# An audio tower layer with a mixture of experts: four FFN steps of one row, two first-layer slots in a bank, and new orders on every engine

## The chip, the cores and the metric

One Trainium2 chip, all 8 NeuronCores. The batch of 32 rows is cut into four rows a core; the cores run the same program on their own rows and exchange nothing. The metric is the device time in microseconds of the slowest core.

## The reference

Each row is 250 x 128 (time x features). A convolution of signs, batch norm, an attention layer with relative bias, and a feed-forward layer with the two best of eight experts, both as residuals:

```python
y = conv(sign(x), sign(kernel))          # 3 taps, 128 -> 64 channels: 248 x 64
h = (y + bias - mean) * rsqrt(var + 1e-3) + beta
z = LN(LN(h))                            # the second with gain and bias
q, k, v = split(z @ qkv_w + qkv_b)       # one head, 64 wide
a = softmax(q @ k.T + rel_bias) * scale
h = h + LN(a @ v @ proj_w + proj_b)
x = LN(h)
s, i = top_k(x @ Wg.T + bg, 2); p = softmax(s)
h = h + sum over e of combine[e] * (relu(x @ W1[e].T + b1[e]) @ W2[e].T + b2[e])
```

All eight experts (hidden width 256) are computed for every position and weighted by `combine`, which is zero for six of them. Matmuls are fp32, except the convolution of signs, which is bf16.

## The kernel before

A row's 248 positions are two tiles of 124 partitions (NJ = 2, T = 124). There are no loops at run time: each engine has one list of named calls, written out by hand, and the lists with the table `BANKS` are the schedule. `BANKS` gives every matmul product a name and a place in one of the eight PSUM banks; the k-th product of a bank may start when the (k-1)-th has been drained (`free`, `fills`, `drains`).

For each row b: `sign(b)`, `conv(b)`, `conv_out(b)` (times the batch-norm scale), `shift(b)` (plus its offset), LayerNorm 0 (`stats`, `moments`, `variance` on VectorE, `power` on POOL, `centre_in`, `normalise_in` on VectorE), `z_T(b)`, `keys_values(b)`, `scores(b)`, `exps`, `prob_T`, `attend(b)`, LayerNorm 1 inside `add_attention(b)`, LayerNorm 2, and `x_T(b)`, the transposed input of the FFN. Attention score tiles and prob_T have numbers 2b and 2b+1.

The FFN runs in steps of rows, `STEP_ROWS = (1, 2, 1)`: rows 0; 1 and 2; 3. In a step each of eight slots (a pair of experts by a half of the hidden width) is one call `w1(m)`, m = 8 x step + slot. It makes two products, `w1_2m` and `w1_2m+1` for the two experts, on the two halves of the array's rows, each 248 or 496 columns wide and in a bank of its own (L441). A `relu(n)` of ScalarE (L574) or VectorE (L883) drains each. `w2(i)`, i = 4 x step + pair of experts, is the second layer (L453); `weigh(i)` (L892) adds the bias and multiplies by the combine weights. The last pair of a step is done row by row (`w2_last`, `weigh_last`, L900). POOL adds the products (`add_products`, L632; `add_last`, L639). `out_all(b)` (L479) multiplies the sum by an identity stacked twice, which adds the two experts' halves and transposes; `out_first` (L471) and `out_last` (L489) do so for row 3 in two parts. `finish(b)` (L907) adds the residual, and the row is stored.

The combine weights come from `gate(s)` (L422), nine kinds of small VectorE operations, `gate_exp(s)` on ScalarE and `comb_T(s)` (L430); ScalarE writes them to DRAM, and SP's queue reads them back with four broadcasts a step (`combine_broadcast`, L266).

`warm=n` puts n idle bf16 matmuls of 256 columns (L301) before a call's wait; 24 more open TensorE's list, 62 in all.

Of the kernel before, what the change touches and what calls it, by code (L numbers as in the profile page):

```python
# [5 lines left out]
F32 = mybir.dt.float32  # L6
# [18 lines left out]
STEP_ROWS = (1, 2, 1)  # L25
# [19 lines left out]
    ("inv qkvT kkW conv2 zT0 kv0_0 zT2 kv2_0 pT3 at1 w1_0 w1_14 gate1_0 last0 w1_33 w1_35 w1_43 w1_46 "  # L45
     "w1_45 last3").split(),
    "conv0 vW zT1 kv1_0 pT1 at0 s7 w1_9 gate0_1 w1_12 w1_31 w1_40 gate2_0 w1_24 w1_32 w1_34 w1_42 y10 w1_44".split(),
    "conv1 conv3 kv1_1 s5 kv3_0 pT6 pT7 at3 w1_11 w1_27 w1_37 w1_23".split(),
    "kv0_1 s2 s4 pT2 pT5 at2 gate0_0 w1_13 w1_19 w1_20 y1 w1_38 y9 y8 last2 out2".split(),
    "s0 kv2_1 pT4 s6 xT0 w1_8 w1_3 y0 w1_39 cT2 w1_29".split(),  # L50
    "s1 pT0 w1_7 w1_2 xT2 gate1_1 w1_26 w1_30 w1_41 w1_22 y5 y6 w1_47".split(),
    "s3 zT3 kv3_1 w1_6 xT1 w1_4 w1_10 cT0 w1_21 cT1 y2 w1_17".split(),
    "w1_1 w1_15 w1_5 w1_18 xT3 w1_36 gate2_1 w1_25 w1_16 y4 w1_28 last1 out0 out1 out3".split(),
]
USE = {name: (bank, k + 1) for bank, names in enumerate(BANKS) for k, name in enumerate(names)}
# [17 lines left out]
def audio_tower(nc, x, by_part, by_chan, by_row_in, table_rev, w1T, w2T, out):  # L73
    ctx = ExitStack()
    with ctx:
# [19 lines left out]
        bn_bias, bn_beta, bn_mean, bn_var = (chan[0:C, A_BN + i:A_BN + i + 1] for i in range(4))  # L95
# [59 lines left out]
        o_sb = [sb(f"o{b}", [T, NJ, C]) for b in range(NB)]  # L155
        gt, oh1, oh2, c1, c2, m8 = (
# [29 lines left out]
        s_h = [sem(f"h_ready{b}") for b in range(NB)]  # L186
        s_ctr = [sem(f"ln{i}_centred") for i in range(3)]
# [28 lines left out]
        s_acc = sem("products_added")  # L216
        s_total = sem("last_pair_added")
# [37 lines left out]
        def _(sp):  # L255
# [19 lines left out]
            load_x(1)  # L275
            sp.dma_start(rowp[:], by_row_in.partition_broadcast(128)).then_inc(s_row, 16)
            load_x(2)
# [12 lines left out]
            combine_broadcast(0); combine_broadcast(1); combine_broadcast(2); store(0); store(1); store(2); store(3)  # L290
# [4 lines left out]
        def _(pe):  # L295
# [24 lines left out]
            def inv_rows(warm=0):  # L320
                ps = free("inv", warm)
                pe.wait_ge(s_diag, 1)
                fills(nc.tensor.matmul(ps[0:T, 0:2 * C], ones[:], diag[:], start=True, stop=True), "inv")
# [23 lines left out]
            def conv(b, warm=0):  # L347
                ps = free(f"conv{b}", warm)
                pe.wait_ge(s_kq, 1)
                pe.wait_ge(s_sign[b], 1)  # L350
                for j in range(NJ):
                    for k in range(TAPS):
                        last = nc.tensor.matmul(ps[0:T, j * C:(j + 1) * C], xs[:, b, j * T + k:j * T + k + T],  # L353
                                                kq[:, k, :], start=(k == 0), stop=(k == TAPS - 1))
                fills(last, f"conv{b}")
# [77 lines left out]
            def w1(m, warm=0):  # L433

                s, slot = m // SLOTS, m % SLOTS
                banks = [free(f"w1_{2 * m + e2}", warm if e2 == 0 else 0) for e2 in range(2)]
                pe.wait_ge(s_w1[slot * W1_LOADS // SLOTS], 32)
                for b in ROWS_OF[s]:
                    wait_drained(pe, f"xT{b}")
                for e2 in range(2):  # L440
                    fills(nc.tensor.matmul(banks[e2][:, 0:N[s]], w1_sb[half_rows(e2), slot, :], xT[s][half_rows(e2), :],  # L441
                                           start=True, stop=True), f"w1_{2 * m + e2}")

            def second_layer(name, s, pair, cols, warm):
# [3 lines left out]
                for k in range(2):  # L448
                    slot = 2 * pair + k
                    for e2 in range(2):  # L450
                        wait_drained(pe, f"w1_{2 * (SLOTS * s + slot) + e2}")
# [13 lines left out]
            def out_first(b, warm=0):  # L465
# [3 lines left out]
                pe.wait_ge(s_acc, 2 * s + 2)  # L469
# [4 lines left out]
            def out_all(b, warm=0):  # L474

                ps = free(f"out{b}", warm)
                pe.wait_ge(s_total, b + 1)
# [16 lines left out]
            keep_busy(psum[USE["inv"][0]], 24)  # L494
# [15 lines left out]
        def _(act):  # L510
            one_col = nc.const_aps.tensor(1.0, [128, 1], F32)
# [7 lines left out]
            def inv_rows_out():  # L519
                drain("inv", bn_rows[:], product("inv")[0:T, 0:2 * C])  # L520
# [9 lines left out]
            def z_T_out(b):  # L530
# [3 lines left out]
                drains(nc.scalar.activation(zT[b][:], product(f"zT{b}")[:, 0:T], ACT.Identity, bias=one_col), f"zT{b}")  # L534
# [22 lines left out]
            def x_T_out(b):  # L557
                s = STEP_OF[b]
                drain(f"xT{b}", xT[s][:, row_columns(b)], product(f"xT{b}")[:, 0:SEQ])
# [10 lines left out]
            def relu(n):  # L570
                s, slot, e2 = n // (2 * SLOTS), n // 2 % SLOTS, n % 2
                expert, k = 2 * (slot // 2) + e2, slot % 2
                wait_filled(act, f"w1_{n}")
                drains(nc.scalar.activation(hid[n][:], product(f"w1_{n}")[:, 0:N[s]], ACT.Relu,  # L574
                                            bias=b1_sb[:, 2 * expert + k:2 * expert + k + 1]), f"w1_{n}")


# [5 lines left out]
            inv_rows_out(); qkv_weights_out(); attn_weights_out(); z_T_out(0); z_T_out(1); keys_out(0)  # L583
# [398 lines left out]
```

## Time and profile before

| | us |
|---|---|
| median of 3 runs | 68.89 (68.36 to 68.96) |
| the profiled execution | 68.27 |
| its span, slowest core (page; an answer of the trace rounds to 66.2) | 66.1 |
| spans of all cores | 65.5 to 66.2 |
| TensorE, VectorE, ScalarE, POOL busy | 61.8, 45.1, 29.9, 20.2 |

The span runs from the first to the last instruction of a core; some 2 us of the execution's time lie around it. TensorE's matmuls overlap, so its busy time is no measure of how full the array is; the chain of waits, which counts each stretch of time once, is the better view for it. VectorE and ScalarE operations of the timeline overlap their neighbours a little, too.

### The profile page before, as it was taken

Reading aid. Unit: us, or ns where it says so; the run is one execution under the profiler, and the core shown is the slowest. Engines: PE = TensorE matmul, PEld = TensorE weight load, DVE = VectorE, ACT = ScalarE, POOL = GpSimd, SP = SyncE. Lnnn points to the kernel's source line nnn. Section 1 sums busy time; section 2 is a strip of 40 time slices with the busy share of each in tenths; the row PEclk is TensorE's granted clock in tenths of the full one; section 3 lists DMA queues with packets and bytes.
Section 4 is the critical chain, followed back from the end, with each engine's and each line's share of the span. In section 5 each row is a group of like instructions: output and inputs, shape, how many; then the busy total and the mean of one; then the engine's idle time right before and its main releaser. Section 6 shows DMA issues by size and latency. Waiting matters only on the chain.

```text
span 66.1 us, 1494 instructions; the slowest of 8 cores (65.5 to 66.2 us)
## 1 busy us (share of the span) xinstructions
PE 61.8 (93%) x445; PEld 37.6 (57%) x445; DVE 45.1 (68%) x223; ACT 29.9 (45%) x89; POOL 20.2 (31%) x34
## 2 busy tenths in 40 slices
PE   5999989999999998999999999999998999999940
PEld 4666759766687794867645336542431444656630
DVE  0077498989384789898969983499826738774430
ACT  2500140478998537938764764267241207120000
POOL 2030069774004434444030000042600527066400
PEclk9999999999999999999999999999999999999999
DMA  0678999600000000000000022403991054001203
GB/s 0 172 168 113 255 168 227 191 10 0 10 0 0 5 0 0 0 10 0 0 0 10 0 77 98 142 0 104 266 221 38 0 174 133 0 0 41 46 9 69
DMA packets 4765, 4.55 MB, mean 69 GB/s; under 512 B 1625, under 2 KB 4630, under 8 KB 4758
## 3 DMA queue, kind: packets, MB, share of 16 engines
q1 hardware_dynamic: 4358, 4.20, 26.5%
q10 hardware_dynamic: 400, 0.27, 1.3%
q8 instruction: 4, 0.07, 0.4%
q14 instruction: 3, 0.02, 0.1%
HBM read 4.18 MB, written 0.29 MB: 67 GB/s over the span
## 4 chain that ended last, share of the span: by engine, by line
PE 92%; ACT 2%; issue 1%; DVE 0%
PE bank L441 25%; PE bank L453 23%; PE bank L301 16%; PE bank L400 6%; PE bank L382 4%; PE bank L479 2%; PE bank L371 2%; PE bank L389 2%; PE bank L410 2%; PE bank L353 2%; PE bank L373 1%; PE bank L422 1%; PE bank L430 1%; PE bank L361 1%; PE bank L471 1%
## 5 line engine op out<-in xcount | busy, mean ns | idle before, releaser
L574 ACT ACTIVATE hid<-bank,part 128x248 f32<-128x248 f32 (+1 forms) x30 | 14.8, 530 | 15.5 <-PE bank L441 15.4
L441 PE MATMUL bank<-xT,w_sb 64*128 64x248 f32 (+1 forms) x96 | 17.4, 470 | 0.3 <-issue 0.3
L453 PE MATMUL bank<-hid,w_sb 128*64 128x248 f32 (+1 forms) x104 | 15.8, 431 | 0.0
L301 PE MATMUL bank<-const-bfloat16-1.0 128*128 128x256 bf16 x62 | 11.2, 327 | 1.4 <-PEq L975 0.8
L600 POOL TENSOR_TENSOR rstd<-vin,half 124x2 f32<-124x2 f32 x12 | 8.4, 703 | 12.9 <-DVE vin L737 6.5
L441 PEld LDWEIGHTS bank<-xT,w_sb 64*128 64x128 f32 x96 | 8.0, 185 | 6.9 <-issue 4.1
L883 DVE TENSOR_SCALAR hid<-bank,part 128x248 f32<-128x248 f32 (+1 forms) x18 | 10.1, 570 | 2.4 <-PE bank L441 2.2
L453 PEld LDWEIGHTS bank<-hid,w_sb 128*64 128x64 f32 x104 | 6.5, 136 | 6.7 <-issue 3.8
L301 PEld LDWEIGHTS bank<-const-bfloat16-1.0 128*128 128x128 bf16 x62 | 6.6, 116 | 4.3 <-issue 0.7
L892 DVE SCALAR_TENSOR_TENSOR prod<-bank,part,cbc 128x248 f32<-128x248 f32 (+1 forms) x9 | 5.0, 557 | 3.5 <-PE bank L453 1.8
L632 POOL TENSOR_TENSOR acc<-prod 128x248 f32<-128x248 f32 (+1 forms) x3 | 2.7, 886 | 14.7 <-DVE prod L892 14.7
L549 ACT ACTIVATE prob<-s_sb,smin 124x248 f32<-124x248 f32 x8 | 4.0, 504 | 1.3 <-DVE smin L771 1.3
L400 PE MATMUL bank<-v,pT 124*124 124x128 f32 x32 | 4.4, 282 | 0.0
L400 PEld LDWEIGHTS bank<-v,pT 124*124 124x124 f32 x32 | 3.8, 186 | 0.7 <-ACT pT L517 0.3
L771 DVE CUSTOM_DVE_ANT_0 s_sb<-bank,hankel 124x248 f32<-124x248 f32 x8 | 3.1, 412 | 1.2 <-PE bank L382 1.1
L632 POOL TENSOR_TENSOR acc<-acc,prod 128x248 f32<-128x248 f32 (+1 forms) x3 | 2.7, 898 | 3.1 <-DVE prod L892 3.0
L900 DVE SCALAR_TENSOR_TENSOR prod<-bank,part,cbc 128x248 f32<-128x248 f32 x4 | 1.9, 475 | 1.9 <-PE bank L453 1.9
L619 POOL TENSOR_TENSOR hb<-h,rowp 124x128 f32<-124x128 f32 x4 | 1.9, 486 | 3.9 <-DMA rowp<-in_by_row 3.7
L517 ACT ACTIVATE pT<-bank 124x248 f32<-124x248 f32 x8 | 3.0, 382 | 0.3 <-PE bank L389 0.3
L639 POOL TENSOR_TENSOR total<-acc,prod 128x248 f32<-128x248 f32 x3 | 2.1, 709 | 3.1 <-DVE prod L900 3.0
L724 DVE BATCH_NORM_AGGREGATE mv<-bn 124x2 f32<-124x6 f32 x24 | 2.9, 163 | 0.1
L718 DVE BATCH_NORM_STATS2 bn<-h 124x6 f32<-124x64 f32 x16 | 2.8, 216 | 0.0
(97 smaller groups left out, 78.0 us busy)
## 6 DMA issues: line engine op xcount, KB each, us to landing
cbc<-c_dram SPq DMA_DIRECT2D x8, 124.0 KB, 3.1
cbc<-c_dram SPq DMA_DIRECT2D x4, 248.0 KB, 6.0
w_sb<-in_w1T SPq DMA_DIRECT2D x4, 128.0 KB, 6.0
w_sb<-in_w2T SPq DMA_DIRECT2D x1, 512.0 KB, 6.5
x_in<-in_x SPq DMA_DIRECT2D x4, 125.0 KB, 5.2
out<-o SPq DMA_DIRECT2D x4, 56.0 KB
part<-in_by_part ACTq DMA_DIRECT2D x1, 206.0 KB, 3.3
hankel<-in_table_rev SPq DMA_DIRECT2D x1, 162.8 KB, 6.9
```

Of the source, the lines that this page charges most:

```text
L301: nc.tensor.matmul(ps[:, 0:256], idle[:, 0:128], idle, start=True, stop=True)
L400: last = nc.tensor.matmul(ps[0:T, 2 * j * C:2 * (j + 1) * C], pT[b][:, k, j * T:(j + 1) * T], v[b][:, k, :], start=(k == 0), stop=(k == NJ ...
L441: fills(nc.tensor.matmul(banks[e2][:, 0:N[s]], w1_sb[half_rows(e2), slot, :], xT[s][half_rows(e2), :], start=True, stop=True), f"w1_{2 * m ...
L453: last = nc.tensor.matmul(ps[C * e2:C * e2 + C, 0:cols.stop - cols.start], w2_sb[:, 2 * pair + e2, k, :], hid[2 * (SLOTS * s + slot) + e2] ...
L517: drains(nc.scalar.activation(dst, src, ACT.Copy), name)
L549: nc.scalar.activation(prob[i][:], s_sb[i][:], ACT.Exp, bias=smin[i][:], scale=-1.0, accum_out=rsum[i // NJ][:, i % NJ:i % NJ + 1]).then_i ...
L574: drains(nc.scalar.activation(hid[n][:], product(f"w1_{n}")[:, 0:N[s]], ACT.Relu, bias=b1_sb[:, 2 * expert + k:2 * expert + k + 1]), f"w1_ ...
L600: nc.gpsimd.tensor_tensor(rstd[i][b][:], vin[i][b][:], half[:, 0:NJ], ALU.pow).then_inc(s_pow[i], 1)
L632: nc.gpsimd.tensor_tensor(acc[i][:], one[:], other[:], ALU.add).then_inc(s_acc, 1)
L771: drains(nc.vector.tensor_tensor_reduce(out=s_sb[i][:], in0=product(f"s{i}")[0:T, 0:SEQ], in1=hankel[:, first:first + SEQ][:, ::-1], scale ...
L883: drains(nc.vector.tensor_scalar(hid[n][:], product(f"w1_{n}")[:, 0:N[s]], b1_sb[:, 2 * expert + k:2 * expert + k + 1], 0.0, ALU.add, ALU. ...
L892: drains(nc.vector.scalar_tensor_tensor(prod[i][:], product(f"y{i}")[:, 0:N[s]], b2_sb[:, pair:pair + 1], cbc[s][:, pair, :], ALU.add, ALU ...
```

## The change

- `STEP_ROWS` is (1, 1, 1, 1). A step of one row takes two slots to a bank: `w1(m)` now makes four products of 248 columns (slots m and m+1, two experts) in two banks, and `relu` drains both slots of a bank with two operations. There are 16 calls of `w1`, 32 of `relu` (20 on ScalarE, 12 on VectorE), four gates, four transposes of combine weights, sixteen broadcasts.
- The batch-norm offset goes into the convolution's accumulation as a matmul of `ones` with a diagonal (`shift(b)` on TensorE); the elementwise shifts are gone. `diag_shift` is made for it, and `inv` holds only the scale.
- `centre_in(0 to 2)` and `centre_ffn(0 to 2)` go to ScalarE, each as two operations; they give mean minus value, and the copies of `zT` and `xT` turn the sign back. `sign(2)` moves from POOL to VectorE.
- `out_all(b)` is two transposes by a plain identity, into 256 columns; `finish(0 to 2)` then adds the two halves with two operations, one on the other.
- Of the sums, VectorE takes `add_products` 2, 3, 5, 0, 6, 7 and `add_last(2)`; POOL keeps `add_last(1)`, `add_products` 4 and 1, `add_last(0)`.
- Idle matmuls: 21 and 30. The third row of x is loaded before the row parameters. The lists of TensorE, ScalarE, VectorE and POOL and `BANKS` are new.

```diff
-STEP_ROWS = (1, 2, 1)
+STEP_ROWS = (1, 1, 1, 1)
+def in_bank(step):
+    return 2 if STEP_ROWS[step] == 1 else 1
...
+        def first_layer(s, slot, e2):
+            k = slot % in_bank(s)
+            return f"w1_{2 * (SLOTS * s + slot - k) + e2}", slice(256 * k, 256 * k + N[s])
...
-            combine_broadcast(0); combine_broadcast(1); combine_broadcast(2); store(0); store(1); store(2); store(3)
+            combine_broadcast(0); combine_broadcast(1); combine_broadcast(2); combine_broadcast(3); store(1)
+            store(0); store(2); store(3)
...
+            def shift(b):
+                pe.wait_ge(s_diag, 2)
+                fills(nc.tensor.matmul(product(f"conv{b}")[0:T, 0:NJ * C], ones[:],
+                                       diag_shift[:].rearrange("c j o -> c (j o)"), start=False, stop=True), f"conv{b}")
...
-                for e2 in range(2):
-                    fills(nc.tensor.matmul(banks[e2][:, 0:N[s]], w1_sb[half_rows(e2), slot, :], xT[s][half_rows(e2), :],
-                                           start=True, stop=True), f"w1_{2 * m + e2}")
+                for slot in range(first, first + in_bank(s)):
+                    for e2 in range(2):
+                        name, cols = first_layer(s, slot, e2)
+                        last = nc.tensor.matmul(product(name)[:, cols], w1_sb[half_rows(e2), slot, :],
+                                                xT[s][half_rows(e2), :], start=True, stop=True)
+                        if slot == first + in_bank(s) - 1:
+                            fills(last, name)
...
-                    last = nc.tensor.matmul(ps[0:T, j * C:(j + 1) * C], total[b][:, j * T:(j + 1) * T], id_twice,
-                                            start=(j == 0), stop=(j == NJ - 1))
+                    last = nc.tensor.transpose(ps[0:T, 2 * C * j:2 * C * (j + 1)], total[b][:, j * T:(j + 1) * T], id_sb)
...
-            keep_busy(psum[USE["inv"][0]], 24)
+            keep_busy(psum[USE["conv0"][0]], 21)
...
-            inv_rows(); conv(0); qkv_weights(warm=6); conv(1); attn_weights(warm=2); value_weights()
-            conv(2, warm=8); conv(3, warm=3); z_T(0, warm=3); z_T(1, warm=3); keys_values(0); keys_values(1)
-            scores(0, warm=1); z_T(2); scores(1); keys_values(2, warm=1); prob_T(0); z_T(3); prob_T(1); scores(2)
-            attend(0); keys_values(3); prob_T(2); prob_T(3); prob_T(4); prob_T(5, warm=7); attend(1); scores(3)
-            attend(2); x_T(0, warm=2); prob_T(6); w1(4, warm=2); w1(3); prob_T(7); w1(0); gate(0); attend(3); w1(7)
-            x_T(1); w1(1); w1(6); w1(2); x_T(2); w2(0); w1(5); gate(1); w1(9); comb_T(0); w2_last(0); w1(13); w1(10)
-            x_T(3); w1(15); w2(1); comb_T(1); w1(18); w1(20); w2(2); gate(2); w1(11); w1(12); w1(19); w2(5); w1(8)
-            w2(9); comb_T(2); w1(16); w2(4); w1(17); w2(6); w1(21); w1(14); w1(23); w2(10); w2_last(1); w2(8)
-            w1(22); out_all(0); w2_last(2); out_all(1); w2_last(3); out_first(3); out_all(2); out_last(3)
+            conv(0, warm=2); inv_rows(warm=1); shift(0); qkv_weights(); conv(1, warm=1); shift(1); value_weights()
+            attn_weights(warm=3); conv(2, warm=4); shift(2); z_T(0, warm=9); conv(3); shift(3); z_T(1)
+            keys_values(0); keys_values(1); scores(0); z_T(2); scores(1, warm=1); keys_values(2); prob_T(0, warm=2)
+            z_T(3, warm=1); prob_T(1); prob_T(2, warm=2); attend(0); prob_T(3); scores(2); keys_values(3); attend(1)
+            scores(3); prob_T(4); prob_T(5, warm=1); attend(2); x_T(0, warm=1); prob_T(6, warm=2); prob_T(7)
+            gate(0); w1(0); attend(3); w1(2); w1(4); x_T(1); w1(6); x_T(2); gate(1); w1(8); gate(2); w1(16); w1(18)
+            w2(4); x_T(3); comb_T(0); w2(1); comb_T(1); comb_T(2); gate(3); w1(24); w1(30); w1(28); w1(20); w1(22)
+            w1(14); w1(10); w1(26); w1(12); comb_T(3); w2_last(1); w2(5); w2(6); w2_last(0); w2(9); w2(8)
+            out_all(1); w2(10); w2_last(2); w2(2); w2(0); w2(13); w2(12); w2(14); w2_last(3); out_all(0); out_all(2)
+            out_first(3); out_last(3)
...
+            exps(1); exps(2); prob_T_out(0); prob_T_out(1); exps(3); prob_T_out(2); keys_out(2); z_T_out(3)
+            values_out(2); prob_T_out(3); keys_out(3); exps(4); exps(5); values_out(3); prob_T_out(4); prob_T_out(5)
+            centre_ffn(0); exps(6); exps(7); x_T_out(0); prob_T_out(6); prob_T_out(7); centre_ffn(1); relu(1)
+            gate_exp(0); relu(0); centre_ffn(2); relu(5); relu(9); x_T_out(1); relu(8); x_T_out(2); relu(13)
+            relu(17); relu(16); gate_exp(1); relu(32); gate_exp(2); relu(36); relu(37); x_T_out(3); comb_T_out(0)
+            comb_T_out(1); comb_T_out(2); relu(48); gate_exp(3); relu(61); relu(56); relu(40); relu(44); relu(29)
+            relu(21); relu(53); relu(25); comb_T_out(3)
...
+            gate_parts(0); normalise_ffn(2); combine(0); add_attention(3); relu(12); gate_scores(1); stats(LN_FFN, 3)
...
+            gate_p2(2); gate_parts(1); gate_parts(2); combine(1); combine(2); gate_scores(3); gate_largest(3)
+            gate_indices(3); gate_difference(3); relu(49); gate_one_hot(3); relu(60); relu(57); gate_exp_sum(3)
+            relu(41); gate_p1(3); relu(45); gate_p2(3); relu(28); gate_parts(3); relu(20); combine(3); relu(52)
+            weigh(1); relu(24); weigh_last(1); weigh(4); weigh(5); add_products(2); weigh(6); add_products(3)
+            weigh_last(0); weigh(9); weigh(8); finish(1); weigh(10); add_products(5); weigh_last(2); add_last(2)
+            weigh(2); weigh(0); add_products(0); weigh(13); weigh(12); add_products(6); weigh(14); add_products(7)
+            weigh_last(3); finish(0); finish(2); finish(3)
```

## Rows read from the trace of the kernel before

**Rows 1.** The page: busy time, share of the span and instructions.

```profile
PE 61.8 (93%) x445; PEld 37.6 (57%) x445; DVE 45.1 (68%) x223; ACT 29.9 (45%) x89; POOL 20.2 (31%) x34
```

**Rows 2.** Chain of waits, FFN: shares; then start us, us, what.

```profile
by line: PE bank L441 24.5%; PE bank L453 22.7%; PE bank L301 16.0%; PE bank L400 6.2%; PE bank L382 3.7%; PE bank L389 2.9%; PE bank L479 2.4%; PE bank L371 2.3%; PE bank L410 2.0%; PE bank L353 1.6%; PE bank L373 1.3%; PE bank L422 1.2%; 
...
25.93 1.04 PE bank L441 x8
...
30.11 1.46 PE bank L441 x12
...
31.93 0.99 PE bank L453 x8
...
55.79 2.66 PE bank L453 x24
...
58.45 0.62 PE bank L441 x4
```

**Rows 3.** Chain of waits, its end, and a pair of transposes (L410).

```profile
37.86 0.36 PE bank L410 x2
...
59.07 0.57 PE bank L479 x4
...
61.21 0.99 PE bank L453 x8
62.19 0.58 PE bank L471 x4
...
63.67 0.29 DVE o L907
```

**Rows 4.** Timeline of the front: start us, us, engine, line, operation.

```profile
7.32 0.29 DVE L698 TENSOR_TENSOR h<-bank,bn_rows 124x128 f32<-124x128 f32 x1 [0.65 <-PE bank L353]
...
8.49 0.35 DVE L718 BATCH_NORM_STATS2 bn<-h 124x6 f32<-124x64 f32 x2
...
10.20 1.43 POOL L600 TENSOR_TENSOR rstd<-vin,half 124x2 f32<-124x2 f32 x2
...
12.47 0.27 PE L361 MATMUL bank<-part,z 124*128 124x124 f32 x1
```

**Rows 5.** Chain of waits, two runs of idle matmuls (L301).

```profile
0.76 5.28 PE bank L301 x24
...
12.30 0.33 PE bank L301 x3
```

**Rows 6.** Groups by line and shape: busy us, mean ns.

```profile
L883 DVE TENSOR_SCALAR hid<-bank,part 128x496 f32<-128x496 f32 x7 | 5.1, 728 | 0.5 <-PE bank L441 0.5
L883 DVE TENSOR_SCALAR hid<-bank,part 128x248 f32<-128x248 f32 x11 | 5.1, 468 | 1.8 <-PE bank L441 1.7
...
L760 DVE TENSOR_TENSOR xn<-centred,rstd 124x256 f32<-124x256 f32 x4 | 1.6, 410 | 0.2 <-issue 0.2
...
L574 ACT ACTIVATE hid<-bank,part 128x248 f32<-128x248 f32 x21 | 9.0, 468 | 9.5 <-PE bank L441 9.5
L574 ACT ACTIVATE hid<-bank,part 128x496 f32<-128x496 f32 x9 | 6.1, 675 | 5.7 <-PE bank L441 5.5
```

**Rows 7.** Busy by stretch: PE, PEld, DVE, ACT, POOL, clock, DMA.

```profile
26.00:42.00 16.00, 16.00 (x116) 9.23 (x118) 13.37 (x81) 10.69 (x28) 3.27 (x5) 1.00 0.15 35
42.00:60.00 18.00, 18.00 (x115) 8.06 (x113) 12.77 (x39) 6.24 (x14) 6.16 (x8) 1.00 0.34 86
```

**Rows 8.** Timeline of VectorE, first and last of nine successive rows.

```profile
26.14 0.35 DVE L718 BATCH_NORM_STATS2 bn<-h 124x6 f32<-124x64 f32 x2
...
28.02 0.48 DVE L883 TENSOR_SCALAR hid<-bank,part 128x248 f32<-128x248 f32 x1 [0.31 <-PE bank L441]
28.42 0.24 DVE L724 BATCH_NORM_AGGREGATE mv<-bn 124x2 f32<-124x6 f32 x2
```

**Rows 9.** Broadcasts (cbc): issue ns, and us to landing (min/median/max).

```profile
L266 SPq DMA_DIRECT2D cbc<-c_dram x12: 574/592/1507, 37.1 to 53.4; - x12
...
DMA to landing us min/median/max: 2.9/3.4/5.8
```

More of the change, by code:

```diff
@@ L155, in audio_tower @@
         o_sb = [sb(f"o{b}", [T, NJ, C]) for b in range(NB)]
+        o_half = [sb(f"o_half{b}", [T, NJ, C]) for b in range(ROWS_OF[-1][0])]
         gt, oh1, oh2, c1, c2, m8 = (
@@ L519, in inv_rows_out, with centre, centre_in, centre_ffn @@
             def inv_rows_out():
-                drain("inv", bn_rows[:], product("inv")[0:T, 0:2 * C])
+                drain("inv", inv_row[:], product("inv")[0:T, 0:C])
+            def centre(i, b, src):
+                act.wait_ge(s_ag[i], b + 1)
+                for j in range(NJ):
+                    last = nc.scalar.activation(centred[i // 2][b][:, j, :], src[:, j, :], ACT.Identity, scale=-1.0,
+                                                bias=mv[i][b][:, j, 0:1])
+                last.then_inc(s_ctr[i][b], 1)
+            def centre_in(b):
+                centre(LN_IN, b, h[b])
+            def centre_ffn(b):
+                centre(LN_FFN, b, h2[b])
             def qkv_weights_out():
@@ L570, in relu @@
             def relu(n):
[L571 to L575, printed above, removed]
+                s, first, e2 = n // (2 * SLOTS), n // 2 % SLOTS, n % 2
+                for slot in range(first, first + in_bank(s)):
+                    name, cols = first_layer(s, slot, e2)
+                    unit = 2 * (2 * (slot // 2) + e2) + slot % 2
+                    wait_filled(act, name)
+                    last = nc.scalar.activation(hid[2 * (SLOTS * s + slot) + e2][:], product(name)[:, cols], ACT.Relu,
+                                                bias=b1_sb[:, unit:unit + 1])
+                drains(last, name)
             def store_last(b):
@@ L902, in weigh_last, with add_products @@
                                                       ALU.add, ALU.mult), f"last{b}")
+            def add_products(i):
+                first = PAIRS * (i // 2)
+                if i % 2 == 0:
+                    for pair in range(2):
+                        wait_drained(dve, f"y{first + pair}")
+                    one, other = prod[first], prod[first + 1]
+                else:
+                    dve.wait_ge(s_acc[i - 1], 1)
+                    wait_drained(dve, f"y{first + 2}")
+                    one, other = acc[i - 1], prod[first + 2]
+                nc.vector.tensor_tensor(acc[i][:], one[:], other[:], ALU.add).then_inc(s_acc[i], 1)
@@ L925, in _ @@
-            gate_one_hot(0); relu(12); add_attention(3); gate_difference(0); stats(LN_FFN, 3); relu(14)
-            gate_exp_sum(0); moments(LN_FFN, 3); gate_p1(0); variance(LN_FFN, 3); gate_p2(0); centre_ffn(3)
-            gate_parts(0); gate_scores(1); combine(0); gate_largest(1); normalise_ffn(3); gate_difference(1)
-            relu(19); gate_indices(1); gate_one_hot(1); gate_exp_sum(1); gate_p1(1); relu(27); gate_p2(1)
-            gate_parts(1); relu(21); combine(1); relu(31); relu(37); relu(40); gate_scores(2); weigh(0)
@@ L930, in _ @@
[L930 to L934 removed]
+                if b in ROWS_OF[-1]:
+                    drains(nc.vector.tensor_tensor(o_sb[b][:], product(f"out{b}")[0:T, 0:NJ * C].rearrange(
+                        "p (j d) -> p j d", j=NJ), h2[b], ALU.add), f"out{b}")
+                else:
+                    halves = product(f"out{b}")[0:T, 0:2 * NJ * C].rearrange("p (j i d) -> p j i d", j=NJ, i=2)
+                    nc.vector.tensor_tensor(o_half[b][:], halves[:, :, 0, :], h2[b], ALU.add).then_inc(s_half[b], 1)
+                    dve.wait_ge(s_half[b], 1)
+                    drains(nc.vector.tensor_tensor(o_sb[b][:], halves[:, :, 1, :], o_half[b][:], ALU.add), f"out{b}")
@@ new lines, in _ @@
+            stats(LN_FFN, 1); variance(LN_ATTN, 2); moments(LN_FFN, 1); gate_scores(0); variance(LN_FFN, 1)
+            gate_largest(0); scaled_eps(3); gate_difference(0); gate_indices(0); add_attention(2); gate_one_hot(0)
+            stats(LN_FFN, 2); stats(LN_ATTN, 3); moments(LN_FFN, 2); moments(LN_ATTN, 3); variance(LN_FFN, 2)
+            gate_exp_sum(0); normalise_ffn(1); gate_p1(0); variance(LN_ATTN, 3); gate_p2(0); relu(4); gate_parts(0)
+            normalise_ffn(2); combine(0); add_attention(3); relu(12); gate_scores(1); stats(LN_FFN, 3)
```

206 lines of the change are left out of this document (94 added, 112 removed).

## The prediction

> **What bounds the kernel now.** I read the page's busy shares first: TensorE is busy 93% of the span, VectorE 68%, ScalarE 45% [rows 1]. The chain of waits comes next, and it hardly leaves TensorE: the two FFN lines and the idle matmuls head its shares [rows 2]. So a microsecond off TensorE's queue is worth up to a microsecond, as long as the engines that empty its banks keep up.
>
> In that chain the groups of the two FFN layers are to be read as runs. A first-layer slot of one row costs (1.46 - 0.62)/2 = 0.42 us inside a run, a second-layer product (2.66 - 0.99)/2 = 0.835 us. A run of one costs 0.62 and 0.99: each change between the layers costs about 0.2 and 0.15 us [rows 2]. The chain's shares by line give first-layer pieces (L441) 24.5% of 66.2, 16.2 us, in 15 runs, of which 32 x 0.42 = 13.4 is array work, so 2.8/15 = 0.18 us a run; second-layer pieces (L453) 22.7%, 15.0 us, in 11 runs, of which 16 x 0.835 = 13.4 is work, so 0.15 us a run [rows 2, 3]. The 26 changes cost 4.4 us.
>
> **FFN order.** The change leaves the array work as it is (32 row-slots, 16 row-products) and reorders it: first-layer runs are w1(0); w1(2), w1(4); w1(6); w1(8); w1(16), w1(18); and nine calls in a row, six runs. Second-layer runs are w2(4); w2(1); six products; eight products, four runs. Cost 6 x 0.18 + 4 x 0.15 = 1.7 us, a saving of **2.7 us**. A fourth step adds one transpose of the combine weights (half of a pair's 0.36 [rows 3], 0.2 us) and one more gate group, which I price the same: **+0.4 us**.
>
> **Sums of the experts.** Two out_all groups stand among the last products now, 0.57 us each (one of them is shown) [rows 3]; afterwards one does, with two transposes in place of four matmuls, and a pair of transposes takes 0.36 us [rows 3]. 1.14 - 0.36: **-0.8 us**.
>
> **Tail.** Now 63.96 - (61.21 + 0.99) = 1.76 us lie between the last product and the last finish [rows 3]. Afterwards VectorE has weigh_last(3), 0.47 + 0.1 to get going, then finish(0) and finish(2), each now two dependent operations, 2 x 0.29 plus a 0.07 wait, then finish(3), 0.29: 0.57 + 1.3 + 0.29 = 2.2 us. TensorE's own work there (two pairs of transposes at 0.36 and two groups like the one at 62.19, 0.58: 1.9 at most) hides under it. **+0.45 us**.
>
> **Front.** The batch-norm shift moves from four elementwise operations to four fp32 matmuls of 128 columns; 11 idle matmuls go. Between conv_out(0) at 7.32 and its statistics at 8.49 lie a shift and the bias chain now, and the first LayerNorm power waits on POOL behind a residual and a sign until 10.20 [rows 4]. Afterwards statistics follow conv_out at once, POOL takes the power first, and z0 can be ready near 10.3. But TensorE meets z_T(0) only behind both weight products, conv(1), conv(2), two shifts and 17 idle ones. From shift(0) at about 7.2 that is 17 x 0.11 = 1.9 [rows 5], about 1.9 for the products and convolutions, 0.4 for the shifts and 0.4 for ScalarE's copy of qkvT between them: 11.8, against 12.47 now [rows 4]. keys_values(0) then waits for vW, which VectorE now has behind stats(2). From there on ScalarE carries copies, eight exps and now six centre operations (two halves each); following its list, the lead of 0.6 is used up there and the first w1 comes as now, at 25.9 [rows 2]. What stays is that prob_T(7) and gate(0) are done before the first w1 and not behind it. I take **-0.3 us**. Bounds: the z0 lead passes through whole, -1.5; ScalarE's twelve extra pieces, at the 0.29 that VectorE needs for 128 elements [rows 4] (3.4 us in all), fall on the path for a third, +1.1.
>
> **The engines that empty the banks.** VectorE loses three shifts and six centres (9 x 0.29), seven 496-wide relus and three 496-wide weighs (10 x 0.73, a weigh priced like a relu); it gains 13 relus and six weighs of 248 (19 x 0.47), seven adds (0.41, as a write of 256 elements) [rows 6], three extra halves, one sign and a fourth gate of nine small operations: about -9.9 + 14.4. Its 45.1 us [rows 1] become 49.5. ScalarE: nine wide relus (6.1) out, 19 narrow ones (8.9), centres (3.4), one gate exp and one copy (0.5) in: 29.9 [rows 1] becomes 36.6. POOL loses about 6 us and was never late.
>
> In 26 to 42 us VectorE is already busy 13.4 of 16 us [rows 7], and that is where it gets more. Successive operations overlap there: those from 26.14 to 28.42 have durations that sum to 2.45 us, yet take 28.42 - 26.14 - 0.31 of wait = 1.97, a factor 0.8 [rows 8]. I walked its new list from normalise_ffn(0) (about 24.3) with such intervals: norm(3) done at 36.2, x_T(3) at 36.3, the fourth gate at 38.6, the nine-call run from 38.8. TensorE alone would start that run at 38.4. With full durations the list (16.8 us of them up to gate_scores(3)) gives 41.4 instead. So a stall between 0 and 2.6; nearest the measured overlap: **+0.6 us**. In the nine-call run each engine empties 18 relus at 0.40 start to start, 7.2 us plus 1.4 of gate on VectorE, against TensorE's 7.7; three pairs of banks let it lag. In the product runs VectorE needs 16 weighs and seven adds, about 10 us, against 12 on TensorE.
>
> By the Trainium skill ("VectorE: DVE Perf Modes", The TRN2 errata), VectorE and ScalarE pay a fixed cost per instruction and one should tile to 512 elements or more, which speaks against halving the width. The rows agree in kind: 2 x 468 - 728 = 208 ns on VectorE, 2 x 468 - 675 = 261 ns on ScalarE [rows 6]. If all of ScalarE's share (9 x 0.26 = 2.3) lay on the path, the time forecast below, 66.2, would be 68.5; the sum counts it as hidden under TensorE.
>
> **DMA.** Combine weights of steps 0 to 2 are written together near 38 to 39.5, so SP issues twelve broadcasts in a row, 0.59 us each. If the first write has landed by 40, the eighth starts at 40 + 7 x 0.59 = 44.1 and lands 3.4 us later [rows 9], 47.5, and weigh_last(1) wants it at about 48.2. Hidden, with a microsecond of slack; what it is late beyond that stops the ring of product banks. rowp is issued one load later (0.4 us); its first reader now comes 2 us later.
>
> **Sum**, on the profiled execution's 68.27 us (span 66.1): -2.7 + 0.4 - 0.8 + 0.45 - 0.3 + 0.6 = -2.35, so 65.9. The median of the three runs lies 0.6 above that execution; I add half: **66.2 us**.
>
> **Rivals.** A, *the drains become the bound*: VectorE's and ScalarE's lists don't overlap better than their durations say, so the stall is 2.6 and not 0.6; in the nine-call run VectorE needs 18 x 0.47 + 1.4 = 9.9 against 7.7, of which the three pairs of banks hide all but some 0.4. For: 13.4 of 16 us busy, and 4.4 us more work. Against: the measured factor 0.8 [rows 8], and VectorE idle 5 of 18 us after 42 us [rows 7]. 66.2 + 2.0 + 0.4 = 68.6. The Trainium skill's rule on narrow tiles, above, leads here.
>
> B, *the front shrinks too*: z0's lead passes on (-1.5 for -0.3) and brings x_T(3) ahead of need (no stall): 66.2 - 1.2 - 0.6 = 64.4. Against: exps and copies on ScalarE are in series from 14 us on.
>
> C, *slower, by the clock*: fewer idle matmuls let TensorE fall to its lower level. The granted clock reads 1.00 throughout, yet the first 24 idle matmuls of 256 columns come every 5.28/24 = 0.22 us (1.2 GHz) and three at 12.30 every 0.11 (2.4 GHz) [rows 5]; the first come right from TensorE's start, the second after it has worked for 11 us with short waits. Any microsecond of array work at the lower level costs another one. It decides from about 3 us of such work on; if it fell for the 8 us before the first w1, of which at least half is array work, +4: 70.2. Against: 51 idle matmuls remain where gaps are, and the new order has no gap on TensorE that I find above 1 us.
>
> **Chances.** Forecast (64.9 to 67.9 by itself) 0.62; A 0.15; B 0.10; C 0.13. 1% (0.7 us) is about what a measurement of this kernel can tell from no change. Faster takes the forecast, B and a fifth of A: 0.76; A's rest is within 1%: 0.11; C slower: 0.13. The range leaves out C and half of B: 64.7 to 68.9.
>
> **What would show it.** Right: ten runs of the two FFN lines in the chain where there were 26, together near 28.5 us (31.2 now); x_T(3) by 37 and the nine-call run from 39; 2.2 us from the last product to the last finish. A would show as TensorE idle between 30 and 41 us released by VectorE or ScalarE; B as the first w1 before 25; C as idle matmuls 0.22 us apart after 8 us. The forecast is wrong if ScalarE's centre operations wait for VectorE's moments with relus queued behind them (centre_ffn(2) before relu(5), relu(9) and x_T_out(1)): that I have only as a 0.1 us wait.

## The result

The changed kernel takes **65.47 us** (median of four runs, 64.92 to 67.94) against 68.92 for the kernel before beside it (68.36 to 69.58): a ratio of 0.950 with an interval of 0.939 to 0.961. The forecast was 66.2 with a range of 64.7 to 68.9. In some executions of either kernel one die is slowed for reasons of its own; such executions are left out of the ratios here and of the times below, and where a trace read below is of one, its time is given with it.

The profiled execution took 64.92 us, 3.35 less than the one of before; the sum had said 2.35 less. Its page, slowest core (3), busy time of each engine:

```profile
span 63.1 us, 1633 instructions; the slowest of 8 cores (61.9 to 63.1 us)
...
PE 58.0 (92%) x493; PEld 43.3 (69%) x493; DVE 46.8 (74%) x246; ACT 33.9 (54%) x113; POOL 14.0 (22%) x27
```

VectorE and ScalarE have more to do than before [rows 1], 1.7 and 4.0 us, but less than the forecast 49.5 and 36.6. TensorE is still the engine the time hangs on. Its timeline, same core (start, us, engine, line, operation, and the wait ahead of it):

```profile
25.34 1.09 PE L462 MATMUL bank<-xT,w_sb 64*128 64x248 f32 x8
...
31.07 0.39 PE L440 MATMUL bank<-part,xT 64*124 64x8 f32 x4
...
32.22 0.28 PE L440 MATMUL bank<-part,xT 64*124 64x8 f32 x4
...
35.24 0.43 PE L428 MATMUL bank<-part,xn 124*128 124x124 f32 x2
...
37.01 0.38 PE L440 MATMUL bank<-part,xT 64*124 64x8 f32 x4
37.25 7.78 PE L462 MATMUL bank<-xT,w_sb 64*128 64x248 f32 x72
44.96 0.27 PE L448 MATMUL bank<-part,comb 124*16 124x124 f32 x1
45.16 2.73 PE L476 MATMUL bank<-hid,w_sb 128*64 128x248 f32 x24
48.58 2.73 PE L476 MATMUL bank<-hid,w_sb 128*64 128x248 f32 x24 [0.69 <-DVE prod L927]
51.24 0.44 PE L502 MATMUL bank<-part,total 128*124 128x128 f32 x2
51.61 7.01 PE L476 MATMUL bank<-hid,w_sb 128*64 128x248 f32 x64
58.55 0.66 PE L502 MATMUL bank<-part,total 128*124 128x128 f32 x4
```

Read it from start to start, since a printed duration holds the modelled end of the last matmul. The first call of layer one (L462) comes at 25.34. The same timeline of before has it at 25.86 (the chain of before, which starts a piece a little later, at 25.93 [rows 2]):

```profile
25.86 1.11 PE L441 MATMUL bank<-xT,w_sb 64*128 64x248 f32 x8
...
33.37 0.50 PE L422 MATMUL bank<-part,xT 64*124 64x8 f32 x8
33.73 1.08 PE L441 MATMUL bank<-xT,w_sb 64*128 64x496 f32 x4
```

In the changed kernel the nine calls run as one block of 7.71 us, the eight last products (L476) as one of 6.94. Between 25.34 and 45.16 TensorE has no wait long enough to be shown. One appears behind that: 0.69 us ahead of the fourth product. VectorE's timeline and the chain of waits say where it is from:

```profile
47.28 0.47 DVE L935 SCALAR_TENSOR_TENSOR prod<-bank,part,cbc 128x248 f32<-128x248 f32 x1 [0.83 <-DMA cbc<-c_dram]
47.67 0.85 DVE L927 SCALAR_TENSOR_TENSOR prod<-bank,part,cbc 128x248 f32<-128x248 f32 x2
```

```profile
36.70 1.40 DMA c_dram<-cT
38.12 0.58 SPq L277
...
39.38 1.30 SPq L277
...
42.63 0.59 SPq L277
43.26 4.00 DMA cbc<-c_dram
47.67 0.86 DVE prod L927 x2
48.58 2.73 PE bank L476 x24
```

The path here is a new one: the write of the combine weights, seven issues on SP's queue of 0.64 us each, one of them 1.30, and then the eighth broadcast, 4.00 us from issue to landing. The product of row 1's last pair of experts (weigh_last(1), L935) is the second product to be weighed and needs the eighth broadcast. The other cores show TensorE idle there for 0.5 to 1.7 us.

By stretch (PE, PEld, DVE, ACT and POOL busy, clock, DMA share and rate), as in [rows 7]:

```profile
26.00:42.00 16.00, 16.00 (x145) 12.27 (x143) 14.50 (x101) 14.36 (x45) 3.06 (x5) 1.00 0.10 20
42.00:60.00 18.00, 17.31 (x157) 11.55 (x153) 14.91 (x42) 3.98 (x11) 2.85 (x4) 1.00 0.39 104
```

VectorE and ScalarE are both busy nine tenths of the first stretch, and yet TensorE is busy in 16.00 of 16. The 0.69 us that TensorE lacks in the second is the wait above.

### The profile page after: what moved, and what is told of

It reads as the page before. It is cut to its first block, busy times and chain, and to the rows that moved or that the text cites. A ratio compares the mean times of both kernels' runs of the same rounds, so it can differ in the third digit from the quotient of the medians.

```text
span 63.1 us, 1633 instructions; the slowest of 8 cores (61.9 to 63.1 us)
## 1 busy us (share of the span) xinstructions
PE 58.0 (92%) x493; PEld 43.3 (69%) x493; DVE 46.8 (74%) x246; ACT 33.9 (54%) x113; POOL 14.0 (22%) x27
## 4 chain that ended last, share of the span: by engine, by line
PE 62%; DMA 9%; ACT 8%; SPq 8%; DVE 6%; issue 3%; DVEq 0%
PE bank L313 14%; PE bank L476 13%; SPq L277 8%; PE bank L462 8%; PE bank L418 7%; DMA cbc<-c_dram 6%; ACT hid L615 6%; PE bank L400 4%; DVE prod L927 3%; PE bank L366 3%; PE bank L407 3%; DMA c_dram<-cT 2%; PE bank L389 2%; PE bank L372 2%; PE bank L428 1%
## 5 line engine op out<-in xcount | busy, mean ns | idle before, releaser
L615 ACT ACTIVATE hid<-bank,part 128x248 f32<-128x248 f32 x40 | 16.2, 472 | 0.9 <-PE bank L462 0.8
L476 PE MATMUL bank<-hid,w_sb 128*64 128x248 f32 x128 | 14.6, 378 | 0.7 <-DVE prod L927 0.7
L462 PE MATMUL bank<-xT,w_sb 64*128 64x248 f32 x128 | 14.9, 377 | 0.0
L462 PEld LDWEIGHTS bank<-xT,w_sb 64*128 64x128 f32 x128 | 11.9, 187 | 1.1 <-ACT hid L615 0.2
L476 PEld LDWEIGHTS bank<-hid,w_sb 128*64 128x64 f32 x128 | 8.6, 136 | 5.8 <-DVE prod L927 1.9
L918 DVE TENSOR_SCALAR hid<-bank,part 128x248 f32<-128x248 f32 x24 | 10.1, 466 | 0.2
L927 DVE SCALAR_TENSOR_TENSOR prod<-bank,part,cbc 128x248 f32<-128x248 f32 x12 | 5.6, 470 | 1.6 <-PE bank L476 1.6
L548 ACT ACTIVATE centred<-h,mv 124x64 f32<-124x64 f32 x12 | 3.5, 340 | 0.4 <-DVE mv L754 0.3
L407 PE MATMUL bank<-part,prob 124*124 124x124 f32 x16 | 2.8, 272 | 0.0
L400 PE MATMUL bank<-kk,zT 64*124 64x248 f32 x16 | 2.7, 420 | 0.0
```

The costliest lines, as they stand in the source:

```text
L400: fills(nc.tensor.matmul(banks[j][0:T, 0:SEQ], zT[b][half_rows(j), :], kk[b][half_rows(j), :], start=True, stop=True), f"s{NJ * b + j}")
L407: last = nc.tensor.transpose(ps[0:T, k * T:(k + 1) * T], prob[i][:, k * T:(k + 1) * T], id_sb[0:T, 0:T])
L462: last = nc.tensor.matmul(product(name)[:, cols], w1_sb[half_rows(e2), slot, :], xT[s][half_rows(e2), :], start=True, stop=True)
L476: last = nc.tensor.matmul(ps[C * e2:C * e2 + C, 0:cols.stop - cols.start], w2_sb[:, 2 * pair + e2, k, :], hid[2 * (SLOTS * s + slot) + e2] ...
L615: last = nc.scalar.activation(hid[2 * (SLOTS * s + slot) + e2][:], product(name)[:, cols], ACT.Relu, bias=b1_sb[:, unit:unit + 1])
L918: last = nc.vector.tensor_scalar(hid[2 * (SLOTS * s + slot) + e2][:], product(name)[:, cols], b1_sb[:, unit:unit + 1], 0.0, ALU.add, ALU.max)
```

## The experiments

Eleven runs on three chips: the first four on one, the next three on a second, the last four on a third. Each is the changed kernel with one edit, except the first of the last four, which is the changed kernel itself, and the last two, which build on the new order of broadcasts. Lines stand one later where an edit adds one.

**The order of the broadcasts.** The theory: the eighth broadcast is late only because it is the eighth. The new order is that in which the products need the halves.

```diff
-combine_broadcast(0); combine_broadcast(1); combine_broadcast(2); ...
+combine_broadcast(0, [0]); combine_broadcast(1, [1]); combine_broadcast(1, [0]); combine_broadcast(0, [1])
+combine_broadcast(2); combine_broadcast(3); store(1)
```

> SP issues the eight broadcasts of steps 0 and 1 in the order: step 0 first half, step 1 second half, step 1 first half, step 0 second half. Nothing else changes. In the changed kernel weigh_last(1) waits 0.8 us for the last of these eight to land (47.26) and TensorE stands 0.7 us in its first run of products. Theory D (the broadcasts bound that place): the second half of step 1 is then issued fourth and not eighth, 4 x 0.63 = 2.5 us earlier, the waits go, and the kernel gains what TensorE stood, 0.5 to 0.7 us: about 64.9 against 65.5. Rival V (VectorE's list bounds the product runs, so TensorE's stand only moves): the wait for the DMA goes, but weighs run at VectorE's pace and the end moves by 0.2 us or less.

It ran in 63.89 and 64.18 us, ratio to before 0.927 (0.918 to 0.936). The traced execution took 65.03 us. TensorE on its core 3, where 2.73 + 0.69 + 2.73 stood:

```profile
45.19 5.28 PE L477 MATMUL bank<-hid,w_sb 128*64 128x248 f32 x48
```

The wait is gone on all eight cores, as theory D had it and against rival V. The gain, 64.0 against 65.3 to 65.5 for the changed kernel, which was measured apart from it, is twice what D gave. That is more than the core of the profile shows; every launch is timed by its slowest core, and others waited up to 1.7 us. On one core (2) another wait came up, for step 3's broadcasts:

```profile
45.90 5.21 DMA c_dram<-cT
...
53.05 5.00 DMA cbc<-c_dram
58.08 0.49 DVE prod L928
```

The write of step 3's weights, 7.8 KB, takes 5.21 us where the first write took 1.40. Twelve broadcasts of 124 KB each were issued ahead of it; that they are what slows it is likely, and was not tested apart.

**The price of a change of tiling.** Eight idle matmuls, one ahead of each call in the nine-call block, against eight in one place of it.

```diff
-w1(24); w1(30); w1(28); w1(20); w1(22)
+w1(24); w1(30, warm=1); w1(28, warm=1); w1(20, warm=1); ...
```

> One idle matmul (256 columns, all 128 rows of the array) before each of eight of the nine successive w1 calls. Its own array work is 8 x 0.11 = 0.9 us. Theory R (a change between the half-array first layer and a full-array matmul costs about 0.17 us each way, which is where the gain of the change comes from): 16 changes more, 2.7 us, so the nine-call run of 7.7 us becomes about 11.3. Rival F (changes are free, only array work counts, and the gain came from elsewhere): 8.6 us. Against the kernel with all eight idle matmuls in one place the difference should be 14 x 0.17 = 2.4 us by R, none by F.

```diff
-w1(24); w1(30); w1(28); w1(20); w1(22)
+w1(24); w1(30); w1(28); w1(20); w1(22, warm=8)
```

> The same eight idle matmuls, all before the fifth of the nine w1 calls: two changes and 0.9 us of array work. Theory R: the nine-call run takes 7.7 + 0.9 + 0.3 = 8.9 us; the time rises by that 1.2 less the 0.7 that TensorE stands for the broadcasts afterwards, 0.5 us. Rival F: 8.6 us and 0.2.

TensorE with the idle matmuls spread (first call, first idle matmul, and the transpose behind the block), and then with them in one place:

```profile
37.26 1.09 PE L462 MATMUL bank<-xT,w_sb 64*128 64x248 f32 x8
38.28 0.28 PE L313 MATMUL bank<-const-bfloat16-1.0 128*128 128x256 bf16 x1
...
48.31 0.27 PE L448 MATMUL bank<-part,comb 124*16 124x124 f32 x1
```

```profile
36.62 3.60 PE L462 MATMUL bank<-xT,w_sb 64*128 64x248 f32 x32
40.15 1.07 PE L313 MATMUL bank<-const-bfloat16-1.0 128*128 128x256 bf16 x8
41.15 4.45 PE L462 MATMUL bank<-xT,w_sb 64*128 64x248 f32 x40
45.53 0.27 PE L448 MATMUL bank<-part,comb 124*16 124x124 f32 x1
```

The block takes 48.31 - 37.26 = 11.05 us spread and 45.53 - 36.62 = 8.91 in one place, with the same matmuls in both. There are 16 changes between first-layer matmuls (row-tiled: each uses 64 rows of the array) and full-array ones in the one, and 2 in the other: 2.14/14 = **0.153 us a change**. The idle matmuls are bf16 and the first layer is fp32, so the price could be one of the type. The changed kernel itself (core 3) speaks against that; there idle matmuls stand between fp32 transposes that use nearly the whole array:

```profile
16.20 0.39 PE L313 MATMUL bank<-const-bfloat16-1.0 128*128 128x256 bf16 x2
16.43 0.38 PE L407 MATMUL bank<-part,prob 124*124 124x124 f32 x2
16.65 0.27 PE L313 MATMUL bank<-const-bfloat16-1.0 128*128 128x256 bf16 x1
16.76 0.27 PE L379 MATMUL bank<-part,z 124*128 124x124 f32 x1
```

From start to start an idle matmul takes 0.11 us there, as among its own kind, and nothing is added. So it is the tiling that is paid for. The prediction had 0.15 to 0.18 for a change between the two FFN layers. No edit here tested that pair alone, but sixteen runs fewer saved 2.4 us (below), 0.15 each. The times are 67.21 (0.973, interval 0.965 to 0.980) and 66.18 (0.957, 0.947 to 0.967). They differ by 1.0 and not by 2.1 us: with the block longer, the spread kernel no longer waits for the broadcast, while the other one still does, by up to 1.43 us of TensorE.

**No idle matmuls in the gaps.** The 30 behind the first 21 are taken out.

> The 30 idle matmuls behind the first 21 are left out (the outputs don't depend on them). They hold 30 x 0.11 to 0.22, about 3.5 us of TensorE's queue before the first w1. Rival C of the prediction (fewer idle matmuls let the clock fall) turned to its end: if the level falls in the attention stretch, matmuls of the same shape take twice their time there and the first w1 comes 2 to 4 us late, 67 to 69 in all. If the level holds, the idle matmuls were only filling waits and the time stays within 0.3 us of the changed kernel, or gains up to 1 where they delayed z_T(0) (nine of them stand before it, 1.0 us).

It ran in 66.19 and 66.69 us (0.962, 0.952 to 0.972), about 1 us more than with them (64.92 to 65.61, measured apart from it); the two intervals of the ratios overlap. The traced execution took 67.69 us. Its core 0 by stretch, columns as above:

```profile
9.00:12.00 3.00, 1.98 (x14) 1.62 (x14) 2.59 (x15) 1.15 (x5) 1.62 (x4) 0.50 1.01 243
12.00:15.00 3.00, 3.00 (x22) 2.66 (x23) 1.47 (x8) 1.50 (x8) 1.77 (x3) 0.50 0.06 25
15.00:18.00 3.00, 3.00 (x18) 1.78 (x14) 1.73 (x10) 2.21 (x10) 0.04 (x1) 0.50 0.00 0
18.00:21.00 3.00, 2.65 (x21) 2.29 (x21) 0.59 (x4) 2.63 (x13) 0.00 (x0) 0.93 0.02 5
```

The granted clock is 0.50 (1.2 GHz) for some nine microseconds, though TensorE is busy in all of 12 to 18. All eight cores fall to it, core 2 for three microseconds only. Four score matmuls (L400) take 1.08 to 1.19 us there and 0.69 at 2.4 GHz, and the first call of layer one comes at 26.89; on the mean of the cores it is 26.19, and 24.59 in the changed kernel. So the mechanism of rival C exists, and the idle matmuls in the gaps keep it away. It costs 1.6 us at that call and about 1 us of the time, not 4.

**The finish, the adds, the centres.** Three parts of the change undone, one each. The changed kernel itself did not run on this chip, so these are read from the traces; the times are 66.48 and 66.77, then 66.58, then 65.90 us.

```diff
-last = nc.tensor.transpose(ps[0:T, 2 * C * j:2 * C * (j + 1)], total[b][:, j * T:(j + 1) * T], id_sb)
+last = nc.tensor.matmul(ps[0:T, j * C:(j + 1) * C], total[b][:, j * T:(j + 1) * T], id_twice, ...)
```

> One part undone: out_all is again four matmuls with the identity stacked twice, and finish one operation, for rows 0 to 2. By the prediction's terms (transposes 0.36 against 0.57 for the one group among the products, and a tail longer by 0.45 from the split finish) this costs 0.2 and gives back up to 0.45: the time between the last product and the last finish goes from 2.05 to about 1.75 us, the whole from 65.5 to about 65.2. Rival (TensorE bounds the tail): out_all(0) and out_all(2) before out_first(3) then make it longer, 0.4 us slower than the changed kernel.

With matmuls again, TensorE on core 3:

```profile
50.97 0.65 PE L502 MATMUL bank<-part,total 128*124 128x64 f32 x4
51.55 7.01 PE L476 MATMUL bank<-hid,w_sb 128*64 128x248 f32 x64
58.49 1.08 PE L502 MATMUL bank<-part,total 128*124 128x64 f32 x8
59.40 0.60 PE L494 MATMUL bank<-part,acc 128*124 128x64 f32 x4
59.84 0.60 PE L512 MATMUL bank<-part,prod 128*124 128x64 f32 x4
```

The group between the products takes 0.58 and not 0.37, and the tail, from the last product to VectorE's last finish, 2.27 us and not 2.10 (60.76 - 58.49 against 60.65 - 58.55). The transposes save 0.21 + 0.17 = 0.38 us, and both differences are the same on the other cores. The expectation was wrong and its rival right: it priced the tail by VectorE's operations alone, but the eight matmuls of the two groups (L502) come first, and the last output (L512) is what VectorE waits for then, by 0.57 us.

In the next, adds 2, 3, 5 and 0 are on POOL again.

> add_products 2, 3, 5 and 0 go back from VectorE to POOL (0.71 us each there, 0.35 start to start on VectorE). Theory V (VectorE's list sets the pace of the eight-product run, 0.875 us a product against TensorE's 0.835, and the end): 1.4 us less on VectorE, so that run takes 6.7 us and not 7.0, the wait in front of weigh(12) to weigh(14) goes, and the kernel gains 0.3 us. Rival P (TensorE paces it, VectorE idles in small pieces anyway): no change within 0.1; a loss of 0.2 or more would mean that POOL's slower adds come late for add_last(1) or add_last(2).

```profile
59.10 0.65 PE L502 MATMUL bank<-part,total 128*124 128x128 f32 x4 [0.27 <-DVE prod L927]
```

The eight-product block is 7.01 us as in the changed kernel, so VectorE's adds don't slow it, against theory V: 0.87 us a product is what it costs. The tail is 0.33 us longer (51.83 + 6.94 = 58.77 to 61.20: 2.43), with a wait of 0.27 ahead of the last transposes. The four adds on VectorE are worth that 0.33.

In the last, six of the eight centre operations are on VectorE again.

> The six centre operations go back from ScalarE (two of 0.34 us each) to VectorE (one of 0.29 each). Theory A (between 26 and 42 us both engines are near full, 14.4 and 14.5 of 16 us, and what is added to either comes late by as much): VectorE's three centre_ffn add 0.6 us before x_T(3), ScalarE has 1.5 us less; the nine-call run starts 0.3 to 0.6 us later than 37.25 and the time is 65.6 to 66.0. Rival S (ScalarE alone is the tighter one there, the chain of waits runs over it from 32.5 to 37): the nine-call run and the combine weights of steps 0 to 2 come 0.5 to 1 us earlier, and because the broadcasts bound the products the whole is 0.5 us faster, 65.0.

ScalarE is busy 30.9 us and not 33.9, VectorE 47.4 and not 46.8. The nine-call block starts at 36.59 on the mean of the cores, and at 36.49 in the changed kernel; neither shows a wait of TensorE ahead of it. Both theories fall: where the centres are done makes no difference to the block, as both engines have enough slack there.

**The front, and the best order.** Four kernels on one chip: the changed kernel itself, and three edits.

> The changed kernel itself, so that the kernels beside it have it on the same chip. Both theories: a median of 65.0 to 66.0 us, first product of the first layer at 25.3 us, and VectorE waits 0.6 to 2 us at the last product of row 1 for the eighth broadcast, with TensorE idle 0.5 to 2 us behind it.

It ran in 65.54 us. Its traced execution took 66.86, and on core 5 the wait for the broadcast was followed by slow matmuls:

```profile
48.86 4.42 PE L476 MATMUL bank<-hid,w_sb 128*64 128x248 f32 x24 [2.17 <-DVE prod L927]
```

After 2.17 us of idle time the granted clock is 0.50 from 50 to 52 us and 24 matmuls take 4.42 us for 2.73. Five cores of other kernels here waited 2.0 to 2.6 us without that, so the wait alone doesn't bring it about; what does stays open.

The next has eight more idle matmuls ahead of the first transpose of z: `z_T(0, warm=17)` for `z_T(0, warm=9)`.

> Eight more idle matmuls (0.11 us each, 0.88 us together) ahead of the transpose of z of row 0, which then runs at 12.6 and not 11.7 us. Theory U, as in the prediction (ScalarE and VectorE use up the lead of the front): the first product of the first layer stays within 0.3 us of 25.3, and the time within 0.3 us. Theory P (the front hangs on TensorE from z on): the first product of the first layer comes 0.6 to 0.9 us later, near 26.1, and the time is 0.6 to 0.9 us longer than that of the changed kernel beside it.

On the mean of the eight cores the transpose comes 0.81 us later (11.93 against 11.12) and the first call of layer one 0.53 (25.27 against 24.74). The times are 66.29 and 67.02 us, at least 0.75 more than the one of 65.54. About two thirds of the delay passes through, against theory U and a little short of theory P. The changed kernel's own cores say the same: their transposes of z lie between 10.37 and 11.72 us, and on every one the first call of layer one follows 13.6 us later. So what follows z on TensorE, and not ScalarE's list, sets that call.

The broadcasts in the new order, and ScalarE copies step 3's weights before its last pair of ReLUs:

```diff
-relu(21); relu(53); relu(25); comb_T_out(3)
+relu(21); relu(53); comb_T_out(3); relu(25)
```

> Broadcasts in the order in which the products need them, and step 3's combine weights copied out by ScalarE ahead of its last ReLU pair. With the new order alone the write of step 3 was issued at 45.9 us and landed at 51.1, and one core waited 1.05 us for its broadcasts. Theory I (the write takes its own time from its issue): issued 0.8 us earlier, it lands near 50.3, the wait for step 3's broadcasts falls to 0.3 us or less, and the time is 1.3 to 1.8 us below that of the changed kernel beside it. Theory Q (the write goes through only when the twelve broadcasts ahead of it are done): it lands at 51 as before, the wait stays up to 1 us, and the time is 1.0 to 1.3 us below.

**64.08 us**, 63.97 to 64.33 in four runs, ratio 0.928 (0.921 to 0.935): 1.5 us below the 65.54 of the changed kernel. No core shows a wait of TensorE between 24 and 58 us. The page of the slowest core, the end of the chain:

```profile
37.26 7.63 PE bank L463 x72
45.10 5.22 PE bank L477 x48
...
50.69 5.26 PE bank L477 x48
```

No broadcast is in it any more. Two cores' VectorE still waits 0.4 and 0.5 us for a broadcast of step 2, without delay to TensorE; for step 3's no engine waits. On core 2 the write goes out 0.7 us earlier (45.19 against 45.90) and the last broadcast 1.0 earlier (52.0 against 53.0), as theory I had it. Beside the new order alone (63.89 and 64.18) no time is gained: the one wait it removes was on one core.

In the last, the broadcasts are cut by pair and not by half of the partitions:

```diff
-src = c_dram[s].rearrange("(r e) n -> e r n", e=2)[e2, pairs]
-sp.dma_start(cbc[s][C * e2:C * e2 + C, pairs, :], src.partition_broadcast(C)).then_inc(s_cb[s][i], 16)
+src = c_dram[s].rearrange("(r e) n -> r e n", e=2)[pair]
+sp.dma_start(cbc[s][:, pair, :], src.unsqueeze(1).broadcast_to([2, C, N[s]])).then_inc(s_cb[s][pair], 16)
```

> As the kernel before, but each broadcast brings one pair of experts to all 128 partitions, with a semaphore of its own, in the very order of the products: as many transfers of the same 124 KB, but the first product that waits needs one of them and not two, the second one and not four. Theory I: no product waits for a broadcast before step 3's; 0 to 0.4 us less than the kernel with halves. Theory Q: the wait at step 3 (1 us at most) is what is left, and it is not shorter: the same time as with halves.

It ran in 92.06 to 92.65 us, a ratio of 1.34 (1.324 to 1.349). From the page, GB/s in 40 slices and a part of the chain:

```profile
GB/s 13 243 86 231 218 151 11 0 4 0 0 0 7 0 4 0 7 11 11 48 50 44 46 48 48 48 48 46 46 49 53 47 46 47 48 46 70 46 4 81
...
43.05 2.56 SPq L274
45.65 2.76 SPq L274
```

The same 124 KB in pieces of the same 992 bytes now flow at 48 GB/s and not at 70 to 230, and each issue holds SP for about 2.6 us where it was 0.6. 124 KB in 2.65 us is 48 GB/s, so each issue seems to wait for a transfer ahead of it. The sixteen issues take 40 us, the products wait for them, and the granted clock falls to 0.61 to 0.71 between 50 and 80 us. Both theories missed. The DMA engines are busy 0.14 to 0.15 of that time, which suggests that the transfers go to a few of the sixteen; it was not tested.

## Why the prediction came out as it did

The direction, the mechanism of the largest term and the time hold: 65.47 lies 0.7 us below 66.2. That the time is so close is in part luck, since several terms missed and two of the misses offset each other. The steps, measured from start to start on the slowest cores (1 before, 3 after):

- **FFN order, -2.7.** Ten runs, as said. In core 3's timeline they add up to 28.8 us for the forecast 28.5, so the term is -2.4. The price of a change is confirmed alone, at 0.153 us. The start of the nine-call block was forecast at 38.8 and came at 37.25.
- **Extra transpose and gate, +0.4.** This step failed: it is 0. The last gate and the last transpose of combine weights do take 0.24 and 0.20 us. But the two-row step's gate had held eight matmuls (0.36 us, 33.37 to 33.73 above), and the two gates in its place take 0.23 and 0.14 (31.07 to 31.30, 32.22 to 32.36), so the four gates together cost what the three did. The four transposes cost 0.1 us more than the three did, and the transposes of x, one of which now stands beside second-layer work, 0.1 less.
- **Sums of the experts, -0.8.** One group of 0.37 for two of 0.57: right, and the undone edit shows 0.21 us a group.
- **Tail, +0.45.** From the last product's end to the last finish it is 60.65 - 58.55 = 2.10 us, and 63.96 - 62.12 = 1.84 before by the same view, in which the group of 62.19 [rows 3] starts at 62.12. So +0.25: VectorE's chain of operations is what the tail waits for, as said, and was priced too high.
- **Front, -0.3.** This step failed: "the lead of 0.6 is used up there and the first w1 comes as now, at 25.9". It came at 25.34 on this core for 25.86 before, and on the mean of the eight cores at 24.59 for 25.41. z's transpose, forecast at 11.8, ran at 11.72. Its lead passed on to the first call, which follows it by 13.6 us on every core; the kernel with eight more idle matmuls shows the same from the other side. To these -0.52 comes that prob_T(7) and gate(0), 0.58 us in before's timeline and counted as 0.3, are done ahead of that call: the term is -1.1, within the bounds of -1.5 and +1.1. The prediction let ScalarE's twelve extra pieces eat the lead; the centres lie beside other work, as the kernel with six of them moved back shows.
- **Stall in the middle, +0.6 (0 to 2.6).** None. x_T(3) was forecast at 36.3 and ran at 35.24. VectorE's total was put at 49.5 and is 46.8, ScalarE's at 36.6 and is 33.9: the list was priced too high, and the front's lead came on top. Rival A, the drains as the bound, falls with it. So does the reading by which the Trainium skill's rule on narrow tiles ("VectorE: DVE Perf Modes", The TRN2 errata) would give 68.5: the fixed cost per instruction shows in [rows 6] (208 and 261 ns; the page states it for sources in SBUF, and these operations read PSUM), but here it is hidden under TensorE.
- **DMA, 0 with a microsecond of slack.** This step failed too. The product that needs the eighth broadcast was put at 48.2 us and asked for it at 46.45 (47.28 less the wait of 0.83), since front and middle were 1.5 us quicker. A slack of 1 became a lack of 0.8: 0.7 us of TensorE on this core, and 1.3 to 1.5 us of the time. The landing itself, forecast at 47.5 and measured at 47.26, agreed by offsetting misses: the first write had landed at 38.1 and not at 40, the seven issues ahead of the eighth took 5.1 us and not 4.1, and the eighth 4.0 and not 3.4.
- **Rival B, the front shrinks too.** Its two steps are what happened: the lead passed on and there was no stall, and the first call came before 25 us on seven of eight cores. Its time of 64.4 left out the wait for the broadcast. The kernels without that wait ran in 63.89 to 64.33 us. So the forecast's time was met because a gain that it denied and a wait that it did not see took away from each other.
- **Rival C, the clock.** It did not occur, with 51 idle matmuls; without 30 of them it does, for about 1 us and not 4.

The terms as measured are -2.4 + 0 - 0.8 + 0.25 - 1.1 + 0 + 0.7 = -3.35 us, and VectorE's last finish moved from 63.96 to 60.65, by -3.31.

## What to carry to other kernels

When a change makes the compute ahead of a transfer's reader faster, price the transfer against the new time of the reader, not the old: here a microsecond of slack turned into the only wait of TensorE in the second half, and the order of issue alone cured it. Issue broadcasts in the order in which they are consumed, and look at every core: the slowest one sets the time, and it isn't always the one with the wait in the profile. Group matmuls by tiling: a change costs 0.15 us, and there were 26. And count what a split step really adds: four gates of one row held the same matmuls as three gates had.

## What the runs showed of the hardware

- A change between row-tiled fp32 matmuls (64 rows) and full-array bf16 ones costs 0.153 us each way. Between full-array fp32 transposes and the same bf16 matmuls no cost shows (0.11 us from start to start).
- A write of 7.8 KB landed in 1.40 us ahead of all broadcasts, and in 5.21 while broadcasts of another queue were under way.
- A broadcast with two source rows spread over all 128 partitions ran at 48 GB/s and held its issuing queue for 2.6 us; the same bytes cut as two rows to one half of the partitions held it for 0.6.
